# Expert stage of a transformer tower: residual and probability travel with the sorted rows, finished rows are scattered to the output

### What does this kernel compute?

```python
logits = x @ router_w + router_b                 # 8 experts
route = softmax(logits, axis=1)
max_prob = max(route, axis=1); max_ind = argmax(route, axis=1)
for e in range(8):
    h = x @ w1[e]                                # 256 -> 2 x 1024
    a, g = split(h, 2, axis=1)
    y = silu(a) * g @ w2[e]                      # 1024 -> 256
    out = where((max_ind == e)[:, None], y, out)
h = h + out * max_prob
```

### What does the change do?

The normalised row, the residual, the probability and the token's number become one row of 514 words (2,056 bytes) in SBUF, and the whole of it is scattered and loaded back. The rows are loaded in three parts (2, 3 and 18 tiles), with the loads of the first three tiles' weights between them. The copy of a finished tile becomes a multiplication by the probability and an addition of the residual, both in the sorted order, and GpSimd scatters each finished tile to the output by the token numbers; padding rows hold the number 2048, which is out of bounds and isn't written. The second DRAM buffer, the gathers, the additions behind them and the four stores are gone.

```diff
-        h_res = sb("h_res", [P, NT, D])
-        xn = sb("xn", [P, NT, D])
+        rows_of_tokens = sb("rows", [P, NT, RW])          # RW = 2 * D + 2
+        xn = rows_of_tokens[:, :, 0:D]
+        h_res = rows_of_tokens[:, :, D:2 * D]
+        row_prob = rows_of_tokens[:, :, 2 * D:2 * D + 1].rearrange("p j o -> p (j o)")
+        row_no = rows_of_tokens[:, :, 2 * D + 1:RW].bitcast(U32).rearrange("p j o -> p (j o)")
...
-        xs, at = view(at, [NET, D])
+        xs, at = view(at, [NET, RW])
...
+                def load_tokens(i):                        # XS_AT = (0, 2, 5, NET)
+                    tiles = slice(XS_AT[i], XS_AT[i + 1])
+                    sp.dma_start(xs[:, tiles], sorted_rows[:, tiles]).then_inc(d_xs[i], 16)
+
                 load_weights(0)
                 sp.wait_ge(d_disp, 16 * NT)
-                sp.dma_start(xs[:, 0:XS0], sorted_rows[:, 0:XS0]).then_inc(d_xs[0], 16)
+                load_tokens(0)
                 load_weights(1)
-                sp.dma_start(xs[:, XS0:], sorted_rows[:, XS0:]).then_inc(d_xs[1], 16)
+                load_tokens(1)
                 load_weights(2)
-                for t in range(NET):
-                    if t + NSLOT < NET:
-                        sp.wait_ge(e2_mm, t + 1)
-                        load_weights(t + NSLOT)
-                    sp.wait_ge(e2_out, t + 1)
-                    sp.dma_start(ys_dram[t * P:(t + 1) * P], ys[:, t % 2]).then_inc(d_ys[t % 2], 16)
-                for b in range(B):
-                    sp.wait_ge(fin, 4 * b + 4)
-                    sp.dma_start(out.rearrange(...)[:, b], h_res[:, 4 * b:4 * b + 4, :].rearrange(...)).then_inc(d_out, 16)
-            sp.wait_ge(d_out, 16 * B if stop == 4 else 16)
+                load_tokens(2)
+                for t in range(NET - NSLOT):
+                    sp.wait_ge(e2_mm, t + 1)
+                    load_weights(t + NSLOT)
+                sp.wait_ge(d_ys[0], 16 * ((NET + 1) // 2))
+                sp.wait_ge(d_ys[1], 16 * (NET // 2))
...
+            pool.iota(row_no, pattern=[[S, B], [D, 2], [1, 2]], base=0, channel_multiplier=2).then_inc(row_no_ok, 1)
...
                 pstep(pool.memset(zero_row, 0.0))
+                pstep(pool.memset(zero_no, B * S))
...
                     pool.indirect_dma_start(out=xs_dram, out_offset=IndirectOffsetOnAxis(ap=pos_i[:, j:j + 1], axis=0),
-                                            in_=xn[:, j, :], in_offset=None).then_inc(d_disp, 16)
-                pool.wait_ge(d_ys[0], 16 * ((NET + 1) // 2))
-                pool.wait_ge(d_ys[1], 16 * (NET // 2))
-                for j in range(NT):
-                    pool.indirect_dma_start(out=yg[:, j, :], out_offset=None, in_=ys_dram,
-                                            in_offset=IndirectOffsetOnAxis(ap=pos_i[:, j:j + 1], axis=0)).then_inc(d_yg[j // 4], 16)
+                                            in_=rows_of_tokens[:, j, :], in_offset=None).then_inc(d_disp, 16)
+                for t in range(NET):
+                    pool.wait_ge(d_xs[tokens_of(t)], 16)
+                    pool.wait_ge(e2_out, t + 1)
+                    pool.indirect_dma_start(out=out, out_offset=IndirectOffsetOnAxis(ap=xs[:, t, RW - 1:RW].bitcast(U32), axis=0),
+                                            in_=ys[:, t % 2], in_offset=None, bounds_check=B * S - 1, oob_is_err=False
+                                            ).then_inc(d_ys[t % 2], 16)
...
-                    pe.wait_ge(d_xs[t >= XS0], 16)
+                    pe.wait_ge(d_xs[tokens_of(t)], 16)
...
-                    dve.tensor_copy(ys[:, t % 2], ps[:, 4 + t % 2, 0:D]).then_inc(e2_out, 1)
-
-                for j in range(NT):
-                    if j % 4 == 0:
-                        dve.wait_ge(d_yg[j // 4], 64)
-                    dve.scalar_tensor_tensor(out=h_res[:, j, :], in0=yg[:, j, :], scalar=pmax[:, j:j + 1], in1=h_res[:, j, :],
-                                             op0=ALU.mult, op1=ALU.add).then_inc(fin, 1)
+                    dve.wait_ge(d_xs[tokens_of(t)], 16)
+                    dve.scalar_tensor_tensor(out=ys[:, t % 2], in0=ps[:, 4 + t % 2, 0:D], scalar=xs[:, t, 2 * D:2 * D + 1],
+                                             in1=xs[:, t, D:2 * D], op0=ALU.mult, op1=ALU.add).then_inc(e2_out, 1)
```

More of the change, by code:

```diff
@@ L30 @@
 MP = HC // 2
-XS0 = 2
+XS_AT = (0, 2, 5, NET)
+RW = 2 * D + 2
 CAT = 4 * D + 2 * NH
@@ L201, in build @@
         assert at <= 43744, at
-        zero_row, _ = view(43744, [D])
+        zero_row, _ = view(43744, [RW])
+        zero_no, _ = view(43744 + RW - 1, [1], U32)
         at = FC * NT * P
@@ L215, in build @@
         lexp, at = view(at, [NT, NE])
-        pmax, at = view(at, [NT])
+        psum, at = view(at, [NT])
         cnt, at = view(at, [3, NT, NE])
@@ L232, in build @@
         ys, at = view(at, [2, D])
-        yg, at = view(at, [NT, D])
         assert at <= 43744, at
-        xs_dram = nc.dram_tensor("xs_dram", [NET * ET, D], F32, kind="Internal").ap()
-        ys_dram = nc.dram_tensor("ys_dram", [NET * ET, D], F32, kind="Internal").ap()
+        xs_dram = nc.dram_tensor("xs_dram", [NET * ET, RW], F32, kind="Internal").ap()
         gate = xn[:, :, :]
@@ L246, in build @@
         consts = sem("consts")
+        row_no_ok = sem("row_no_ok")
         wtok_ok = sem("wtok_ok")
@@ L285, in build @@
         ln1_out = sem("ln1_out")
-        d_out = sem("d_out")
         d_zero = sem("d_zero")
@@ L296, in build @@
         d_ew = [sem(f"d_ew{i}") for i in range(NSLOT)]
-        d_xs = [sem("d_xs0"), sem("d_xs1")]
+        d_xs = [sem(f"d_xs{i}") for i in range(3)]
         et_mm = sem("et_mm")
@@ L305, in build @@
         d_ys = [sem("d_ys0"), sem("d_ys1")]
-        d_yg = [sem(f"d_yg{b}") for b in range(B)]
-        fin = sem("fin")
         d_w = sem("d_w")
@@ L431, in rows_of, with tokens_of @@
             return slice(P * half, P * half + P)
+        def tokens_of(t):
+            return sum(t >= first for first in XS_AT[1:-1])
         def out_tile(n):
@@ L610, in _ @@
                     load_queries(j // 4 + 1)
[L611 to L614, removed]
             if stop >= 3:
@@ L640, in _ @@
                 sorted_rows = xs_dram.rearrange("(t p) n -> p t n", p=P)
+                def load_tokens(i):
+                    tiles = slice(XS_AT[i], XS_AT[i + 1])
+                    sp.dma_start(xs[:, tiles], sorted_rows[:, tiles]).then_inc(d_xs[i], 16)
                 load_weights(0)
                 sp.wait_ge(d_disp, 16 * NT)
-                sp.dma_start(xs[:, 0:XS0], sorted_rows[:, 0:XS0]).then_inc(d_xs[0], 16)
+                load_tokens(0)
                 load_weights(1)
-                sp.dma_start(xs[:, XS0:], sorted_rows[:, XS0:]).then_inc(d_xs[1], 16)
+                load_tokens(1)
                 load_weights(2)
-                for t in range(NET):
-                    if t + NSLOT < NET:
-                        sp.wait_ge(e2_mm, t + 1)
-                        load_weights(t + NSLOT)
-                    sp.wait_ge(e2_out, t + 1)
-                    sp.dma_start(ys_dram[t * P:(t + 1) * P], ys[:, t % 2]).then_inc(d_ys[t % 2], 16)
-                for b in range(B):
-                    sp.wait_ge(fin, 4 * b + 4)
-                    sp.dma_start(out.rearrange("(b f p u) c -> p b f u c", b=B, f=2, u=2)[:, b],
-                                 h_res[:, 4 * b:4 * b + 4, :].rearrange("p (f u) c -> p f u c", u=2)).then_inc(d_out, 16)
-            sp.wait_ge(d_out, 16 * B if stop == 4 else 16)
+                load_tokens(2)
[4 more added lines that the diff above has]
+                sp.wait_ge(d_ys[1], 16 * (NET // 2))
         @block.gpsimd
@@ L787, in _ @@
                 pstep(pool.memset(zero_row, 0.0))
-                pool.dma_start(xs_dram.rearrange("(t p) n -> p t n", p=P), zero_row.unsqueeze(1).broadcast_to([P, NET, D])
+                pstep(pool.memset(zero_no, B * S))
+                pool.dma_start(xs_dram.rearrange("(t p) n -> p t n", p=P), zero_row.unsqueeze(1).broadcast_to([P, NET, RW])
                                ).then_inc(d_zero, 16)
@@ L848, in _ @@
                 pool.wait_ge(d_zero, 16)
+                pool.wait_ge(row_no_ok, 1)
                 for j in range(NT):
                     pool.indirect_dma_start(out=xs_dram, out_offset=IndirectOffsetOnAxis(ap=pos_i[:, j:j + 1], axis=0),
-                                            in_=xn[:, j, :], in_offset=None).then_inc(d_disp, 16)
-                pool.wait_ge(d_ys[0], 16 * ((NET + 1) // 2))
-                pool.wait_ge(d_ys[1], 16 * (NET // 2))
-                for j in range(NT):
-                    pool.indirect_dma_start(out=yg[:, j, :], out_offset=None, in_=ys_dram,
-                                            in_offset=IndirectOffsetOnAxis(ap=pos_i[:, j:j + 1], axis=0)).then_inc(d_yg[j // 4], 16)
+                                            in_=rows_of_tokens[:, j, :], in_offset=None).then_inc(d_disp, 16)
[5 more added lines that the diff above has]
```

(5 more changed lines are left out.)

### What does the profiler show before the change?

One profiled execution on the slowest core, in us unless ns is written; L12 is line 12 of the kernel. 1 busy time (PEld: TensorE's weight loads), 2 busy tenths in 40 slices (PEclk: granted clock), 3 DMA queues, 4 the chain that ended last, 5 costly groups with the idle time before them and its releaser, 6 DMA issues.

```text
span 1407.9 us, 33922 instructions
## 1 busy us (share of the span) xinstructions
PE 1174.5 (83%) x14705; PEld 744.3 (53%) x14742; DVE 749.0 (53%) x1570; ACT 540.9 (38%) x941; POOL 314.0 (22%) x424
## 2 busy tenths in 40 slices
PE   7888999899899999999796757666778099999991
PEld 5653222222222236675444646555657099999991
DVE  4367998789799302334587764656247111121112
ACT  2314778567577842115646323222012011111110
POOL 3224101655603040010306011432002400000004
PEclk9999999999899999988695655555558599999996
DMA  8954003003000122000000000000000599888853
GB/s 319 228 160 147 32 22 73 20 22 72 17 30 24 33 76 74 0 1 0 2 0 2 3 2 5 5 5 5 4 7 1 183 383 325 311 310 304 290 186 123
DMA packets 73920, 133.95 MB, mean 95 GB/s; under 512 B 9420, under 2 KB 50956, under 8 KB 67884
## 3 DMA queue, kind: packets, MB, share of 16 engines
q1 hardware_dynamic: 71484, 124.58, 26.8%
q0 software_dynamic: 2288, 7.21, 1.5%
HBM read 107.59 MB, written 24.12 MB: 94 GB/s over the span
## 4 chain that ended last, share of the span: by engine, by line
PE 66%; DVE 14%; issue 7%; POOL 6%; ACT 3%; DMA 3%; SPq 0%; POOLq 0%; DVEq 0%; ACTq 0%
PE ps L1601 12%; PE ps L1266 7%; PE ps L1253 7%; PE ps L1612 6%; PE ps L1194 5%; PE ps L1316 4%; PE ps L1327 4%; DVE arena L1853 3%; PE ps L1206 3%; PE ps L1531 2%; PE ps L1510 2%; DVE arena L1855 2%; DVE arena L1654 2%; PE ps L1362 1%; PE ps L1498 1%
## 5 line engine op out<-in xcount | busy, mean ns | idle before, releaser
L1654 DVE TENSOR_REDUCE arena<-ps 128x1 f32<-128x512 f32 x512 | 327.1, 685 | 56.6 <-PE ps L1194 54.4
L934 ACT ACTIVATE arena<-ps 128x1024 f32<-128x1024 f32 x256 | 247.9, 1022 | 74.3 <-PE ps L1253 74.2
L1601 PEld LDWEIGHTS ps<-arena 128*128 128x128 f32 x1472 | 170.3, 194 | 3.1 <-issue 1.0
L1601 PE MATMUL ps<-arena 128*128 128x128 f32 x1472 | 170.7, 277 | 1.1 <-issue 0.7
L1266 PE MATMUL ps<-arena 128*32 128x512 f32 x1024 | 137.9, 611 | 0.6 <-ACT arena L934 0.6
L1253 PE MATMUL ps<-arena 98*128 98x512 bf16 (+1 forms) x479 | 134.2, 386 | 3.3 <-ACT arena L934 0.7
L2031 DVE TENSOR_TENSOR arena<-ps,arena 128x256 f32<-128x256 f32 x92 | 39.1, 425 | 164.7 <-ACT arena L1121 164.7
L1194 PE MATMUL ps<-arena 64*128 64x512 bf16 (+2 forms) x508 | 115.9, 393 | 9.1 <-DMA arena<-q_rest 5.3
L1121 ACT ACTIVATE arena<-ps 128x256 f32<-128x256 f32 x92 | 35.3, 384 | 207.2 <-PE ps L1601 207.2
L1194 PEld LDWEIGHTS ps<-arena 64*128 64x128 bf16 (+2 forms) x512 | 28.9, 93 | 159.7 <-DVE arena L1654 131.9
L680 POOL TENSOR_TENSOR rstd<-var_eps,minus_half 128x1 f32<-128x1 f32 x64 | 38.6, 604 | 248.0 <-DVE var_eps L1640 247.9
(11 more groups left out here) (233 smaller groups left out, 1673.0 us busy)
## 6 DMA issues: line engine op xcount, KB each, us to landing
arena<-in_ew SPq DMA_DIRECT2D x23, 2048.0 KB, 8.0
arena<-in_ew SPq DMA_DIRECT2D x23, 1024.0 KB, 10.9
arena<-in_x_t SPq DMA_DIRECT2D x4, 2048.0 KB, 14.3
q_main<-arena SPq DMA_DIRECT2D x8, 512.0 KB, 6.0
arena<-q_main SPq DMA_DIRECT2D x8, 512.0 KB, 7.0
av_dram<-arena SPq DMA_DIRECT2D x16, 256.0 KB, 2.0
xs_dram<-arena POOLq DMA_DIRECT2D x1, 2944.0 KB, 13.4
ys_dram<-arena SPq DMA_DIRECT2D x23, 128.0 KB, 10.4
```

What stands on the lines that cost most here:

```text
L934: act.activation(prob[:, n % 2, 2 * g:2 * g + 2, :], ps[:, 2 * g:2 * g + 2, :], ACT.Exp, scale=DH ** -0.5).then_inc(exp_out, 1)
L1601: mm = pe.matmul(ps[:, m, (2 * half + i) * ET:(2 * half + i + 1) * ET], ew1[:, slot, c, col:col + P], xst[:, t % 2, c, :], start=(c == 0), ...
L1654: dve.tensor_reduce(mxq[:, m % 2, half, qt, c:c + 1], ps[:, bank, :], AX.X, ALU.max).then_inc(max_out, 1)
```

### How long did it take before?

| what | value |
|---|---|
| median of 3 runs | 1408.05 us |
| the profiled execution's own time | 1409.67 us |
| its span in the profile | 1407.9 us |
| TensorE busy | 1174.5 us, 83% of the span |
| VectorE, ScalarE, GpSimd busy | 749.0, 540.9, 314.0 us |
| 64 matmuls of the first weights, all tiles (L1601) | 170.7 us |
| 16 matmuls of the second weights, all tiles (L1612) | 83.6 us |
| weights of an expert: 2048 KB and 1024 KB, issue to landing | 8.0 and 10.9 us (median) |
| TensorE's granted clock over the span | 0.84 |

### What was predicted before the run?

TensorE was taken to set the expert stage's pace, 10.8 us per tile, leaving only its ends and the first tiles' weight stream open to change. 1408 - 25 (end) + 1.5 (start) + 2.4 (stall) = 1387 us, range 1381 to 1396.

### Faster or slower?

Run time went down by 1.1%.

The changed kernel takes 1391.89 us in the median of 4 runs (1387.96 to 1394.67), against 1407.86 us for the kernel before (4 runs, 1407.05 to 1408.3): a ratio of 0.9885, 95% interval 0.9859 to 0.9911, or 16 us less. The profiled execution took 1394.67 us, its span is 1392.7 us.

The account below looks back on a forecast made before the run.

Parts of the forecast that it names:

- The end: Behind the last tile's copy: one scatter, about 5 us, replaces 30 us of store, gathers, additions and output stores; 25 us go.
- GpSimd's pace: In the dispatch: one scatter per 1.27 us was expected to hold with 2,056-byte rows, since it works per row.
- the strongest way to end slower: Dispatch 20 us longer as scatter time follows bytes, half-rate loads stalling early tiles 10 us: about 1413 us; slower, chance 0.05.
- The landing and the first load: At the stage's start: the last scatter's landing and the first load of sorted rows grow by perhaps 1.5 us together.
- The wait ahead of the fourth tile: Early weight stream: fourth tile's weights, behind 15 MB at 349 GB/s, come late; 3 us stall, less 0.65 for the third tile.
- The sum: Whole kernel: 1408 - 25 + 1.5 + 2.4 = 1387 us, range 1381 to 1396; faster by over 0.2%, chance 0.93.

### Why was the prediction right, and where its sizes were off?

**The main cause.** The kernel became faster since the gather, the additions and the stores behind the last tile are gone: from VectorE's last instruction of the tile loop to the end of the span it takes 5.92 us instead of 30.45. With the residual left out of the sorted rows, which takes away most of the added bytes and leaves the new end as it is, the kernel took 1383.44 us against 1406.77 for the one before in the same set of runs. The whole change gives 11 us back in the same stage, 3.7 up to the first tile and 7.3 inside the loop (4.7 and 6.0 in a second profile of the same kernel), both through the bytes of the longer rows. The first was shown by loading the first tile's weights only behind the dispatch, the sixteen scatters that sort the rows (their median time to landing fell from 7.5 to 3.2 us), the second by loading most of the sorted rows behind the weights of the fourth to sixth tile (the wait of 5.8 us is gone).

**The end** was forecast at 25 us less, and measured 24.5. The step held that one scatter behind the last addition would take the place of the gathers, the additions and the stores. Its terms agree less well than its total, and that part is luck. The forecast added 0.3 us to start, 1 us of GpSimd and 2.4 us to land, and rounded up to 5. But the 2.4 us, read from the kernel before, run from the start of GpSimd's instruction (1118.42) to the load that waited for its landing (1120.84), so GpSimd's 1 us was counted twice. In the changed kernel, from the end of the last addition (1387.26), it takes 0.86 us until the scatter starts, 2.1 us from its start to its landing, 0.98 of them GpSimd's, and then 2.2 us until GpSimd's closing DRAIN instruction ends (1392.45), which the forecast didn't have. In all five profiles with the new end that DRAIN takes 4.55 us. In the kernel before it ended at 1404.3 us, ahead of the issue of the last store (1404.66), and cost nothing. The last two tiles are padding for these inputs, and their scatters move no rows (0.00 MB in the DMA's totals), which was not foreseen either; a part-full one just before, of 0.08 MB, behind the end of the weight stream, landed in 2.3 us.

**GpSimd's pace** was forecast to stay, since it goes by rows and not by bytes. It stayed, with 0.96 us and 0.30 us of gap for 128 rows of 1,024, 1,032 and 2,056 bytes; that it goes by the number of rows is not shown, as every scatter had 128. This settles the larger part of the strongest way to end slower, 20 us more of dispatch. Its other part was a load at half the rate through unaligned rows, with a stall of 10 us in the early tiles. The rate didn't halve (385 GB/s with these rows among the bytes), but a stall of 10 us is nearer to the 7.3 us below than the forecast's 2.4.

**The landing and the first load** were put at 1.5 us more, and measured 3.7: 2.6 for the last scatter, 1.1 for the load (4.7 and 4.95 in two more profiles with the same rows and the same order up to there). The step that failed took the landing of the kernel before and added a little, as if the scatters ran alone. They run beside the load of the first tile's 3.15 MB of weights. Together that is 7.4 MB in place of 5.2, and in the changed kernel the DMA engines stay full nearly up to the last landing, where before they were no longer full from about 1114 us on, almost 7 us ahead of it. It takes both: with the weights' load moved behind the dispatch the last scatter landed in 3.07 us instead of 5.02, and with short rows beside the weights in 2.99.

**The wait ahead of the fourth tile** was forecast for the right tile and with the right mechanism, the rows that stand ahead of its weights, and charged with 3 us less 0.65 for the third tile's. It measured 7.3 in all, as the terms of the two timelines show: +5.80 for the wait, +2.45 for the 64 matmuls behind it (9.75 us instead of 7.30), -0.65 and -0.08 for the third tile, -0.20 for the first. Three things were mis-sized. The wait was counted with 15 MB at 349 GB/s, from 1122 to 1165 us. The rate was too low: 349 GB/s is the mean of a window whose first 3 us are nearly idle (371 GB/s in the rest of it), and the changed kernel's DMA engines moved 385 GB/s from 1122.9 to 1167.7 us. The bytes were too few: in that time they moved 17.2 MB. Of the 2.2 MB more, 0.5 are the rest of the first rows, 0.2 the scatters, and 1.5 the fifth tile's first weights, issued at 1152.48 us: of the 951 packets of 8 KB or more in that time, 4 are of the instruction queues and 768 the first weights of the second to fourth tile, which leaves 179. The two errors work against each other. 15 MB at 385 GB/s are through at 1161.9 us, just when TensorE wanted the weights, so the wait that was forecast came out of the low rate, and the wait that was measured came from bytes that the forecast didn't count. And the clock was left out: TensorE's granted clock fell to its lower level in the wait, and over the tile behind it was 0.74 of full speed. With the rows loaded in parts behind the weights, the same tile ran at 1.00 in 7.30 us.

By the Trainium skill, "DMA: Bandwidth & Descriptors", section "Two DMAs through the same engine are not ordered", the descriptors of one queue on one engine start in order; the trace agrees, in that the fourth tile's weights, issued behind 4.74 MB of rows, landed after 22.9 us and, issued ahead of them, after 10.2 (the 2,048 KB part).

**The sum.** 1387 was forecast with a range of 1381 to 1396; 1391.89 was measured. The profiles differ by 15.2 us: -24.5 at the end, +3.7 up to the first tile, +7.3 in the loop, and -1.7 ahead of the dispatch, where the start of the first scatter wanders by 4 us among six profiles and no effect of the change is shown. So the stage was forecast at 21 us less and gave 13.5; the two terms that were too small, by 2.2 and 5.0 us, make up nearly all of that, and the total came nearer than they did through what lies outside the stage and the spread of the runs. In the second set of runs the changed kernel took 1395.3 us, 11.5 less than the kernel before in the same set, so the gain has about the size of 11 to 16 us, with a spread of some 6 us from run to run of the same kernel that is not explained here.

### What carries over to other kernels?

A transfer that is put into a queue ahead of a load on the critical path is charged at what it delays, not at its own size: add up the bytes ahead of each load that is waited for, and hold their time against the moment at which it is wanted. Rows that are wanted only from the sixth tile on can be loaded in parts, each behind the weights that are wanted first. And where TensorE is made to wait, look at the granted clock of the work behind the wait before you call the wait the whole price. A rate for such a sum is read from a stretch in which the engines are full all through.

### What did the runs show of the hardware?

TensorE had run at its full clock of 2.4 GHz (1.00) up to the wait of 5.8 us, and the clock fell to its lower level within it: a mean of 0.84 over the wait, 0.74 over the tile behind it, which took 2.45 us longer. In the repeated run 6.41 us of waiting cost 1.6 us more (8.88 instead of 7.30, at 0.82 over the tile), and with the first tile's weights loaded behind the dispatch 4.49 us cost 3.0 us more (10.30, at 0.70). So the price behind the wait didn't grow with its length here; what sets it is open. A wait of 0.65 us, in the kernel before, left the third tile at 1.00. The Trainium skill, "TensorE: Matmul & The Clock Gate", section "HAM oscillation — how this bites in real kernels", says that a wait on a DMA can throttle the clock so that the work behind it starts cold; the trace agrees, with these numbers.

The core's DMA engines moved 385 GB/s over 45 us and 398 to 402 GB/s in stretches of 6 to 10 us. The Trainium skill, "DMA: Bandwidth & Descriptors", section "Specifications", gives about 358 GB/s as the limit of HBM for one core, half of what a stack gives two; here, with the kernel on one core, the measurement is above it, and it decides.

An issue of SyncE can be held up while earlier transfers are under way: in the changed kernel that of the last rows took 8.37 us and that of the fourth tile's first weights 9.32, where later ones in the same queue take 0.37 to 0.38. That the queue was full then is a reading; no run shows it.

GpSimd's closing DRAIN, behind an indirect DMA, took 4.55 us in each of the five profiles that end with a scatter, and ended 2.2 us behind that scatter's landing in the changed kernel (1392.45 and 1390.2 us).
